# Selection one tile at a time, an earlier row bounce, the first normalisation on VectorE, and new turns

### Which function is being tuned?

```python
# L0: keep the half of the channels with the largest keys, per sample
score = mean_over_tokens(x)                     # (B, C)
key = cond ** (1.0 / score)
sel = key >= sort(key)[C - C // 2]
alpha = sum(score) / sum(where(sel, score, 0))
x = x * ((sel & (cond < 0.9)) * alpha)[:, None, :]
# L1: normalisation scaled and shifted by rows made from cond, 16-head attention
def sln(h): return (cond @ Wg.T + bg)[:, None] * (layernorm(h) * ln_g + ln_b) + (cond @ Wb.T + bb)[:, None]
q, k, v = split(sln(x) @ Wqkv.T + bqkv)
h1 = (softmax(q @ k.T) / 16 @ v) @ Wp.T + bp + x
x = sln(h1) + h1
# L2: linear attention, softmax of q over features and of k over tokens
xn = layernorm(x) * norm_g + norm_b
y = softmax(xn @ Wq + bq) @ (softmax(xn @ Wk + bk, axis=tokens).T @ (xn @ Wv + bv))   # per head
scale, shift = split(silu(cond) @ emb_W + emb_b)
x = x + cond * (silu((layernorm(y) * sn_g + sn_b) * (1 + scale) + shift) @ out_W + out_b)
# L3: graph attention over the first 20 tokens, twice (adj and its transpose)
sf = concat(x, where(row_is_zero, 0, cond)) @ W_self.T + b_self
out = sf
for d, A in enumerate((adj, adj_transposed)):   # A: (B, 64, 20, 11)
    w = softmax(where(A.sum(-1) > 0, qk(sf, d) / 4, NEG) + A @ w_bias + b_bias)
    out = out + (w @ sf[:, :20]) @ Wout[d] + bout[d]
x = x + relu(out)
```

### Which lines change?

Each tile's selection becomes the first four steps of that tile's own stream on TensorE and VectorE, with operations on one tile's columns in place of two tiles'. SyncE bounces the first two rows right behind the load of `side1`, ahead of `rowvec` and everything later, and waits in its list for the rows to be made; it also loads `mask_bd`. The third row is written ahead of `label` and `adj` and spread ahead of the last weights. The first normalisation is one VectorE operation that needs no negated product of mean and scale from GpSimd. All four `ORDER` strings are new.

```diff
 ORDER = {
-    "act": "piipdi1iaa13a203d1120331122333030c11232202102c03032c2031233312c22i0130313i1i2103022003111302i100213302123202111320312100000",
-    "pool": "ii12i30aa23a0133312212123332000231102130301i20i32132201011030120",
-    "pe": "pqppqqappqpqq1a2a130a13012313232020331133031123212212002300332022310233123102310201321303103203103123012123201201212130230100120331011220000",
-    "dve": "apqppqpqpqaaq12a30131211333022230010323122301323223030131223023113021230012031101302100212100031212030",
+    "act": "piipaa1a312i1iic3302c21313033023221201i2303100232i33021312i22013033c110123c022030111321200013331020121120232312000100",
+    "pool": "ii1320iaaa3133203322211132130022031i12030301i2103120311202002310",
+    "pe": "01230123a12013210a32a130a13213310232020331330321322211220310310023230230123132120132031030123231030213103121231020110210230120023102120233100100",
+    "dve": "a021301213210a2301a132a33200131231133202320032301223101323320320132213130231012230120311013021002011020023210103",
 }
 
 
 STEPS = {
-    "select_products": "p_score p_keyt0 p_keyt1 p_cnt p_sums",
-    "select_vectors": "p_rec p_mul p_key p_gt0 p_gt1 p_sel p_stat p_alpha p_mask",
-    "products": """p_mrow l1_zt l1_k l1_v l1_q l1_e l1_pt0 l1_pt1 l1_av0 l1_av1 l1_ot l1_wp
+    "products": """p_score p_keyt p_cnt p_sums p_mrow l1_zt l1_k l1_v l1_q l1_e l1_pt0 l1_pt1 l1_av0 l1_av1 l1_ot l1_wp
         l2_zt l2_k l2_v l2_ekt l2_eqt l2_ctx l2_y l2_yt l2_o
         l3_xt l3_sfp l3_st l3_k l3_q0 l3_q1 l3_aff l3_v l3_pt0 l3_pt1 l3_av0 l3_av1""",
-    "moved": """n1_z l1_h l1_qt l1_vbd l1_p0 l1_p1 l1_pts0 l1_pts1 l1_ots
+    "moved": """l1_h l1_qt l1_vbd l1_p0 l1_p1 l1_pts0 l1_pts1 l1_ots
         n2_z l2_xn l2_ke l2_ek l2_qe l2_eq n2b_z l2_h l2_e0 l2_e1
         l3_xts l3_sft l3_qt l3_vbd l3_p0 l3_p1 l3_pts0 l3_pts1""",
-    "vectors": """l1_x n1_st n1_mv l1_kbd l1_max0 l1_max1 l1_sub0 l1_sub1 l1_rec l1_o
+    "vectors": """p_rec p_mul p_key p_gt p_sel p_stat p_alpha p_mask l1_x n1_st n1_mv n1_z l1_kbd l1_max0 l1_max1 l1_sub0 l1_sub1 l1_rec l1_o
         l1_h1 n1b_st n1b_mv l1_a l1_x2 n2_st n2_mv
         l2_kmax l2_kb l2_qv l2_qmax l2_ksum l2_krec l2_qsum l2_qrec l2_ctxs
         l2_yr n2b_st n2b_mv l2_hv l2_s0 l2_s1 l2_og l2_x3
         l3_nz l3_sf l3_cn l3_tm l3_kbd l3_z0 l3_max0 l3_z1 l3_max1 l3_rec l3_o l3_r l3_fin""",
-    "sums": "n1_rs n1_nm l1_xb l1_hb n1b_rs n2_rs n2_nm l2_xb l2_qsub l2_kw n2b_rs n2b_nm l3_qn l3_qb l3_sfb l3_sub0 l3_sub1 l3_add",
+    "sums": "n1_rs l1_xb l1_hb n1b_rs n2_rs n2_nm l2_xb l2_qsub l2_kw n2b_rs n2b_nm l3_qn l3_qb l3_sfb l3_sub0 l3_sub1 l3_add",
 }
...
+        SUMS = 2 * KC * TB
...
-        stat = sb("stat", [P, NT // 2, KC, 2, 2 * TB])
-        score = [stat[:, g, :, 1, :] for g in range(NT // 2)]
+        stat = sb("stat", [P, NT, KC, 2, TB])
+        score = [stat[:, n, :, 1, :] for n in tiles]
...
             sp.dma_start(side_vec[1], a["side1"]).then_inc(s["ld_side1"], 16)
+            sp.wait_ge(s["p_turned"], 1)
+            sp.dma_start(kept[:, 0:2], side_rows[0:B, 0:2]).then_inc(s["p_kept"], 16)
+            sp.dma_start(mask_bd[:], a["mask_bd"]).then_inc(s["ld_mask"], 16)
+            sp.wait_ge(s["p_kept"], 16)
+            spread(sp.dma_start, 0, 2, "p_rows")
             sp.dma_start(rowvec[:], a["rowvec"].rearrange("(o n) -> o n", o=1).to_broadcast([P, len(ROWVECS) * C + 1])
                          ).then_inc(s["ld_row"], 16)
             sp.dma_start(w[:, slice(*WEIGHT_LOADS[1])], a["w"][:, slice(*WEIGHT_LOADS[1])]).then_inc(s["ld_w1"], 16)
             for h in range(2):
                 sp.dma_start(cond_row[64 * h:64 * h + 64],
                              a["cond"].rearrange("(t h) c -> h t c", h=2)[h:h + 1].to_broadcast([64, NT, C])).then_inc(s["ld_cond"], 16)
+            sp.wait_ge(s["p_qrow"], 1)
+            sp.dma_start(kept[:, 2:3], side_rows[0:B, 2:3]).then_inc(s["p_kept_q"], 16)
             sp.dma_start(label[:], a["label"]).then_inc(s["ld_label"], 16)
             sp.dma_start(adj[:], a["adj"]).then_inc(s["ld_adj"], 16)
-            sp.dma_start(w[:, slice(*WEIGHT_LOADS[2])], a["w"][:, slice(*WEIGHT_LOADS[2])]).then_inc(s["ld_w2"], 16)
-            sp.wait_ge(s["p_qrow"], 1)
-            sp.dma_start(kept[:, 2:3], side_rows[0:B, 2:3]).then_inc(s["p_kept_q"], 16)
             sp.wait_ge(s["p_kept_q"], 16)
             spread(sp.dma_start, 2, 3, "p_rows_q")
+            sp.dma_start(w[:, slice(*WEIGHT_LOADS[2])], a["w"][:, slice(*WEIGHT_LOADS[2])]).then_inc(s["ld_w2"], 16)
...
                 norm_scale("n1")
-                norm_shift("n1")
                 yield
...
-            act.dma_start(mask_bd[:], a["mask_bd"]).then_inc(s["ld_mask"], 16)
...
-            def rows_out():
-
-                yield
-                act.wait_ge(s["p_turned"], 1)
-                act.dma_start(kept[:, 0:2], side_rows[0:B, 0:2]).then_inc(s["p_kept"], 16)
-                yield
-                act.wait_ge(s["p_kept"], 16)
-                spread(act.dma_start, 0, 2, "p_rows")
...
-                yield
-                normalize(x1[n][:], "n1")
                 yield
...
             def tile(n):
                 X, Y = bank_x[n], bank_y[n]
                 yield
-                pe.wait_ge(*done("p_mask", n // 2))
+                pe.wait_ge(s["ld_small"], 16)
+                pe.wait_ge(s["ld_x", n], 16)
+                for k in range(KC):
+                    i = pe.matmul(Y[:, TB * k:TB * k + TB], x[n][:, k * P:(k + 1) * P], mean_of, start=True, stop=True)
+                i.then_inc(s["p_score", n], 1)
+                yield
+                pe.wait_ge(s["ld_ident"], 16)
+                pe.wait_ge(*done("p_key", n))
+                for b in range(TB):
+                    for k in range(KC):
+                        at = TB * n + b
+                        i = pe.transpose(Y[:, b * C + k * P:b * C + (k + 1) * P], lkey[:, k, at:at + 1].to_broadcast([P, P]), ident[:])
+                i.then_inc(s["p_keyt", n], 1)
+                yield
+                pe.wait_ge(s["ones_set"], 1)
+                pe.wait_ge(*done("p_gt", n))
+                for b in range(TB):
+                    for mh in range(KC):
+                        for k in range(KC):
+                            at = mh * TB + b
+                            i = pe.matmul(Y[:, at:at + 1], greater[n][:, k, b, mh * P:(mh + 1) * P], ones_b[:],
+                                          start=(k == 0), stop=(k == KC - 1))
+                i.then_inc(s["p_cnt", n], 1)
+                yield
+                pe.wait_ge(s["ld_const"], 16)
+                pe.wait_ge(*done("p_stat", n))
+                for k in range(KC):
+                    i = pe.matmul(Y[:, SUMS:SUMS + 2 * TB], ones[:], stat[:, n, k].rearrange("p q b -> p (q b)"),
+                                  start=(k == 0), stop=(k == KC - 1))
+                i.then_inc(s["p_sums", n], 1)
+
+                yield
+                pe.wait_ge(*done("p_mask", n))
...
+                def normalize(src, name):
+
+                    dve.wait_ge(*done(name + "_rs", n))
+                    dve.tensor_scalar(z[n][:], src, mv[n][:, 0:1], rstd[n][:], ALU.subtract, ALU.mult).then_inc(s[name + "_z", n], 1)
 
                 def by_sample(dst, gain, bias):
 
...
                                               ALU.mult, ALU.add)
                     return i
 
+                by_half = Y[:, 0:KC * TB].rearrange("p (k b) -> p k b", k=KC)
+                bs = slice(TB * n, TB * n + TB)
+                yield
+                dve.wait_ge(*done("p_score", n))
+                dve.reciprocal(lkey[:, :, bs], by_half).then_inc(s["p_rec", n], 1)
+                dve.tensor_copy(score[n], by_half)
+                dve.wait_ge(s["p_ln"], 1)
+                dve.wait_ge(*done("p_rec", n))
+                dve.tensor_tensor(lkey[:, :, bs], lkey[:, :, bs], lnr[:, :, bs], ALU.mult).then_inc(s["p_mul", n], 1)
+                dve.wait_ge(*done("p_mul", n))
+                dve.tensor_scalar(lkey[:, :, bs], lkey[:, :, bs], LOG_MIN, LOG_MAX, ALU.max, ALU.min).then_inc(s["p_key", n], 1)
+                yield
+                dve.wait_ge(*done("p_key", n))
+                dve.wait_ge(*done("p_keyt", n))
+                dve.tensor_tensor(greater[n], bc(Y.rearrange("p (b c) -> p b c", b=TB), 1, KC), bc(lkey[:, :, bs], 3, C),
+                                  ALU.is_lt).then_inc(s["p_gt", n], 1)
+                yield
+                dve.wait_ge(*done("p_cnt", n))
+                dve.scalar_tensor_tensor(sel[:, :, bs], by_half, KEEP - 0.5, rng[:, :, bs], ALU.is_lt, ALU.mult).then_inc(s["p_sel", n], 1)
+                dve.scalar_tensor_tensor(stat[:, n, :, 0, :], by_half, KEEP - 0.5, score[n], ALU.is_lt, ALU.mult).then_inc(s["p_stat", n], 1)
+                yield
+                dve.wait_ge(*done("p_sums", n))
+                dve.wait_ge(*done("p_sel", n))
+                sums = Y[:, SUMS:SUMS + 2 * TB].rearrange("p (q b) -> p q b", q=2)
```

(15 more changed lines are left out.)

### Where does the old version spend its time?

The page is one execution under the profiler, slowest core; times in us unless marked ns, Lnnn a source line. Parts: engine busy times, 40 slices in busy tenths (PEclk is TensorE's granted clock), DMA queues, the critical chain, the costliest instruction groups (busy, mean ns, idle before and its releaser), DMA issues.

```text
span 134.9 us, 3317 instructions; the slowest of 8 cores (133.1 to 134.9 us)
## 1 busy us (share of the span) xinstructions
PE 113.3 (84%) x1284; PEld 94.1 (70%) x1284; DVE 91.8 (68%) x252; ACT 75.4 (56%) x195; POOL 49.0 (36%) x91
## 2 busy tenths in 40 slices
PE   0579769979999999869896989999999999989600
PEld 0568444867888788748664858798899978978500
DVE  0218696945899499897999788978435843347970
ACT  0910013489484997557768975169219184968300
POOL 1100005399000014737749265824700376015420
PEclk9999965899999999999999999999999999999985
DMA  6799999999966400000000000000000000000004
GB/s 118 162 325 295 277 342 241 222 256 211 209 177 165 91 0 5 0 0 0 2 0 5 0 2 0 0 5 0 0 5 2 0 0 5 0 5 5 0 0 155
DMA packets 4673, 11.09 MB, mean 82 GB/s; under 512 B 692, under 2 KB 3132, under 8 KB 4164
## 3 DMA queue, kind: packets, MB, share of 16 engines
q1 hardware_dynamic: 3378, 9.37, 27.0%
q10 hardware_dynamic: 1280, 1.51, 4.7%
HBM read 10.33 MB, written 0.55 MB: 81 GB/s over the span
## 4 chain that ended last, share of the span: by engine, by line
PE 46%; DVE 25%; ACT 9%; issue 6%; DMA 5%; POOL 5%; ACTq 1%; DVEq 0%; POOLq 0%
PE bank L562 14%; DMA x<-in_x 5%; PE bank L570 4%; DVE stats L911 3%; ACT prob L533 3%; PE bank L693 3%; ACT z L451 3%; PE bank L576 3%; PE bank L637 3%; POOL rstd L322 3%; PE bank L768 2%; PE bank L792 2%; PE bank L681 2%; PE bank L803 2%; DVE q1t L1056 2%
## 5 line engine op out<-in xcount | busy, mean ns | idle before, releaser
L322 POOL TENSOR_TENSOR rstd<-mv,neg_half 128x1 f32<-128x1 f32 x16 | 8.9, 560 | 29.0 <-DVE mv L913 29.0
L562 PE MATMUL bank<-orow,w 128*128 128x40 f32 (+1 forms) x128 | 15.7, 281 | 0.0
L562 PEld LDWEIGHTS bank<-orow,w 128*128 128x128 f32 x128 | 14.8, 192 | 0.8 <-issue 0.6
L562 PE MATMUL bank<-ht,w 128*128 128x128 f32 x96 | 13.1, 283 | 0.9 <-ACT ht L490 0.8
L406 ACT ACTIVATE vbd<-neg_half 128x544 f32<-128x544 f32 (+1 forms) x8 | 6.9, 870 | 12.1 <-DVE side_rows L851 12.1
L451 ACT ACTIVATE z<-x,nmean,rstd 128x256 f32<-128x256 f32 x12 | 7.1, 602 | 11.6 <-POOL nmean L327 11.6
L562 PEld LDWEIGHTS bank<-ht,w 128*128 128x128 f32 x96 | 11.5, 191 | 2.7 <-issue 2.5
L570 PE MATMUL bank<-w,ht 128*128 128x256 f32 x48 | 12.0, 387 | 0.3 <-ACT ht L522 0.3
L374 POOL TENSOR_TENSOR prob<-prob,max 128x320 f32<-128x320 f32 x8 | 5.8, 726 | 15.3 <-DVE max L1045 15.3
L570 PEld LDWEIGHTS bank<-w,ht 128*128 128x128 f32 x48 | 8.5, 190 | 1.7 <-issue 0.9
L339 POOL TENSOR_TENSOR x<-h,sample_rows 128x256 f32<-128x256 f32 x4 | 2.9, 726 | 17.6 <-DVE h L953 17.6
(11 more groups left out here) (155 smaller groups left out, 296.2 us busy)
## 6 DMA issues: line engine op xcount, KB each, us to landing
w<-in_w SPq DMA_DIRECT2D x2, 1024.0 KB, 14.4
w<-in_w SPq DMA_DIRECT2D x1, 1792.0 KB, 30.0
sample_rows<-kept ACTq DMA_DIRECT2D x2, 512.0 KB, 13.6
rowvec<-in_rowvec SPq DMA_DIRECT2D x1, 896.5 KB, 14.5
adj<-in_adj SPq DMA_DIRECT2D x1, 880.0 KB
first_w<-in_first_w SPq DMA_DIRECT2D x1, 768.0 KB, 13.6
first_w<-in_first_w SPq DMA_DIRECT2D x1, 512.0 KB, 7.5
cond_row<-in_cond SPq DMA_DIRECT2D x2, 256.0 KB, 18.5
```

The lines of the kernel that those rows point to most:

```text
L322: pool.tensor_tensor(rstd[n][:], mv[n][:, 1:2], neg_half[:], ALU.pow).then_inc(s[name + "_rs", n], 1)
L562: i = pe.matmul(dst[:, mh * n:(mh + 1) * n], W(name, k, mh * P, mh * P + P), rhs(k), start=(k == 0), stop=(k == KC - 1))
```

### How long did it take before?

| what | before |
|---|---|
| median of 3 runs | 137.46 us (137.32 to 137.59) |
| the profiled execution | 136.74 us, span 134.9 us |
| PE busy | 113.3 us (84%) |
| PEld busy | 94.1 us (70%) |
| DVE busy | 91.8 us (68%) |
| ACT busy | 75.4 us (56%) |
| POOL busy | 49.0 us (36%) |
| chain that ended last | PE 46%, DVE 25%, ACT 9%, DMA 5%, POOL 5% |

### What was expected?

The prediction took TensorE to set the pace where the change acts, with loads filling the DMA engines until about 35 us. It summed 137.5 + 2 (stall) - 1 (closed gaps) to about 138.3 us, range 134.8 to 141.5 us.

### Faster or slower?

The edit cost 6.4% of the run time.

The change made the kernel slower: 146.59 us (145.73 to 148.45, 4 runs) against 137.49 us, a ratio of 1.0643 with a 95% interval of 1.0593 to 1.0693. The forecast was 138.3 us with a range up to 141.5 us, so the time lies 5 us outside. In three of five executions of the kernel with the casts moved back (median over all five 145.08 us), and in all six of the one with the adjacency loaded ahead, two to six cores ran at a granted clock of about 0.82 and the time was 145 to 147 us; the ratios leave such executions out, and of the second kernel the spans of its other cores are compared.

What follows compares the result with a forecast made beforehand.

Steps and rivals of the forecast that it cites:

- this wait: ScalarE's first cast of the adjacency, at its sixteenth turn at about 33 us, would wait some 3 us for the load.
- TensorE running out of work at the third tile's energies: While ScalarE waits for the adjacency, TensorE would have no work at the third tile's energies; about 2 us reach the end.
- the share of it that reaches the end: Of ScalarE's wait of some 3 us for the adjacency, about 2 us were to reach the kernel's end.
- the gain: New turns may close gaps later in the kernel; they were given about 1 us.
- The landing of the adjacency: The load of `adj`, put at about 30 us before the change and at 36 to 38 us after it.
- the start: Landing of `adj` before the change, about 30 us: `cond_row` at 26.5 us, then 880 KB at some 240 GB/s.
- the shift: `adj` lands later because the queue runs dry some 4 us and 512 KB of spread rows go ahead.
- a dry queue: SyncE waits for two rows finished at 18.8 us, about when `side1` landed; the queue runs dry for some 4 us.
- Four normalisations left ScalarE: Four normalisations of 0.60 us each leave ScalarE; most of that was said to lie beside a busy TensorE.
- dense TensorE work started no earlier: No earlier start of dense TensorE work was expected, since all tiles' keys are still turned before the first count.
- the 2 to 3 us that the forecast gave to the selection: The selection adds small VectorE operations, some 2 to 3 us in all, where VectorE is already full.
- a faster outcome: `adj` arrives in time and gaps close between 50 and 80 us: about 135.5 us; faster by over 0.2% had chance 0.40.

### Why was the prediction wrong?

**The main cause.** The changed kernel lost its time in one stall. ScalarE's new order puts the first cast of the adjacency at its sixteenth turn, and SyncE's new list lets the adjacency land at 47.2 us on the slowest core. There ScalarE stood still for 12.7 us, and TensorE for 12.7 us behind it. With the two casts moved back and all else of the change kept, the kernel took 133.85 us instead of 146.59 us. With the casts left early and the adjacency loaded ahead of SyncE's wait, the six cores at a clock above 0.93 took 130.0 to 131.9 us (two at 0.82 took 143 us), against 139.9 to 146.7 us for the eight of the changed kernel. Both parts are needed: the new list alone in the kernel before gave 136.66 us, and the changed kernel with the old list gave 135.6 us, both without a wait for the adjacency of more than 1.0 us.

**The mechanism and the direction held.** The prediction named this wait, at this turn, at about 33 us (ScalarE was ready at 34.5 us), and TensorE running out of work at the third tile's energies; the energies that stalled were the second to run, those of stream `3`. What failed is the size of three terms: the wait, which rests on where the adjacency lands, the share of it that reaches the end, and the gain. The sum was also added wrongly: 137.5 + 2 - 1 is 138.5 us, not 138.3. With the measured terms it is 137.5 + 12.2 - 3.4 = 146.3 us, where 12.2 us is what the place of the two casts was worth and 3.4 us what the kernel without the stall gained.

**The landing of the adjacency was put at 36 to 38 us; it was 47.2 us on the slowest core.** Already by its own numbers, with ScalarE ready at 33 us, the wait would have been 3 to 5 us, and the low end was taken. Two errors add. First, the start: the prediction took 30 us for the old list, from the landing of `cond_row` and 240 GB/s. With an early cast in the kernel before, the latest core had it at 34.1 us. From the median landing of `cond_row` at 26.5 us that is 880 KB in 7.6 us, about 119 GB/s of its own, while the spread rows moved beside it. Second, the shift: it was forecast as 4 us of a dry queue and 2 us for 512 KB of rows. The page of the kernel before has two transfers of 512 KB each:

```profile
sample_rows<-kept ACTq DMA_DIRECT2D x2, 512.0 KB, 13.6
```

So 1,024 KB go ahead, an estimated 4.3 us at 244 GB/s. The dry stretch was put from the landing of `side1` at 18.3 us on. With nothing issued behind it, `side1` (into `eqt` on the page) landed earlier, 11.9 us after its issue at 4.27 us:

```profile
eqt<-in_side SPq DMA_DIRECT2D x1, 192.0 KB, 11.9
```

The DMA strip reads 0 and 1 for the two slices from 14.7 to 22.0 us, and the engines lost 7.2 us, not 4. 7.2 + 4.3 = 11.5 us; the latest landing among the cores moved by 46.0 - 34.1 = 11.9 us with the new list alone in the kernel before. That agreement is loose, since part of the rows moved beside the adjacency under the old list too. Core by core, the casts that waited in both began 8.6 to 13.1 us later in the changed kernel than in the kernel before with early casts.

**One landing was given for all cores, where the latest counts.** Over the eight cores of the profiled execution:

| core | 0 | 1 | 2 | 3 | 4 | 5 | 6 | 7 |
|---|---|---|---|---|---|---|---|---|
| first cast starts, us | 47.2 | 44.6 | 40.4 | 43.8 | 41.3 | 42.1 | 43.2 | 42.1 |
| its wait, us | 12.7 | 10.2 | 7.2 | 8.6 | 5.8 | 9.3 | 9.4 | 9.3 |
| span, us | 146.7 | 143.9 | 139.9 | 142.4 | 141.3 | 141.6 | 142.4 | 141.9 |

The core with the longest wait ended last. With the casts moved back the eight spans lie within 130.0 to 132.3 us.

**A stall of 3 us was to reach the end as 2 us.** More of it did. In the kernel before with early casts, the wait of 3.85 us on the slowest core went with 3.2 us of time (interval 1.9 to 4.5 us), which alone would not refute two thirds. In the changed kernel the long wait reached the end whole, and it also cost clock: on every core the profiled span was longer than with the casts moved back by more than the wait, by 0.8 to 4.1 us. The energies of one tile behind the wait, and those of the next at full clock (timeline of core 0):

```profile
49.32 1.99 PE L675 MATMUL bank<-kbd,q1t 64*64 64x256 f32 x16 [12.70 <-ACT vbd L459]
51.24 3.78 PE L553 MATMUL bank<-ht,w 128*128 128x128 f32 x16
54.95 1.32 PE L663 MATMUL bank<-w,ht 128*64 128x128 f32 x16
56.19 1.09 PE L675 MATMUL bank<-kbd,q1t 64*64 64x256 f32 x16
```

TensorE had been idle for 12.7 us; the granted clock was 0.54 from 49 to 56 us, close to the lower of its two levels (1.2 of 2.4 GHz). The energies took 1.99 in place of 1.09 us, the next 16 matmuls 3.78 in place of 2.05 us as in the kernel before, and L663 1.32 in place of 1.09 us: 2.9 us more. The Trainium skill, TensorE: Matmul & The Clock Gate, "What's actually happening", states that the array's clock is halved when it has been idle; this trace agrees, 1.99 against 1.09 us for 16 matmuls of the same shape. On core 0, 12.7 + 2.9 = 15.6 us stand against a measured 146.7 - 132.3 = 14.4 us between the two spans; the kernel with the casts moved back had its own low clock there, 0.84 from 26 to 36 us, where the changed kernel had 1.00 from 26 to 34 us.

**What the change gives was put at 1 us and was 3.4 us.** With the casts moved back the ratio to the kernel before is 0.9754 (0.9699 to 0.981), or 3.4 us of 137.15 us. Four normalisations left ScalarE (12 of them fell to 8), and dense TensorE work started no earlier (the first projection began at 25.6 us before, 26.0 us after), both as forecast. VectorE's busy time rose by 4.1 us, of which the four normalisations at 0.41 us are 1.7 us; the rest fits the 2 to 3 us that the forecast gave to the selection. Which part makes the 3.4 us was not settled: the one kernel that put the normalisation back, in turns that were not chosen anew, took 139.04 us, with TensorE waiting up to 2.0 us at a time for normalisations. The prediction also named a faster outcome, about 135.5 us with the adjacency there in time and gaps closed between 50 and 80 us. With the adjacency in time it came near that or below it: 133.85 us with the casts moved back, 135.6 us with the old list; and TensorE was busy for 27.4 of those 30 us with the casts moved back, against 26.4 us in the kernel before, at full clock in both.

**The long list behind one wait.** SyncE issues in order, so a wait in its list holds all loads behind it: it issued nothing from 5.4 to 18.8 us, and the DMA engines' share fell to 0.07. The queue then kept its order too: the 8 KB write of the third row, issued at 24.3 us, let SyncE go on only at 39.3 us, behind `rowvec`, the second weights and `cond_row`. The Trainium skill, DMA: Bandwidth & Descriptors, "Queues, rings and completion order", states that on each DMA engine descriptors are consumed in ring order; the trace agrees, with 15 us for 8 KB.

### What carries over to other kernels?

An in-order engine that takes a side job early inherits the landing time of that job's data. Whenever a list of loads is reordered, list every first use of what moved back, find its turn on its engine, and compare it with the new landing on the slowest core. A wait put into the issuing engine's list should stand behind enough queued transfers to cover it; here they ran out at 15 to 16 us and the wait ended at 18.8 us. A small write that others wait for should not stand behind megabytes on the same queue. Read a row's "x2, 512 KB each" as 1,024 KB.

### What did the runs show of the hardware?

- The landing of the same load in the same execution differed by 6.8 us between cores: the cast that waited for it began at 40.4 us on core 2 and at 47.2 us on core 0.
- Two cores of one execution can be granted different clocks for the same work. With the first normalisation on ScalarE again, TensorE waited for normalisations for at most 2.0 us at a time on both core 3 and core 5; from 26 to 36 us it was granted 0.50 on core 3 and 1.00 on core 5. What decided between them was not tested.
- Issuing the second half of a spread of rows held ScalarE for 1.90 us while the DMA engines' share was 1.07 (2.34 us for that issue, 0.66 us for the half before it). Where the share was 0.57, from 20 to 25 us of the changed kernel, SyncE issued both halves in 1.30 us.
